# The last two contraction chunks of a recurrence as three fp16 passes

**Profiler page.** The page is one execution under the profiler, slowest core; times in us unless marked ns, Lnnn a source line. Parts: engine busy times, 40 slices in busy tenths (PEclk is TensorE's granted clock), DMA queues, the critical chain, the costliest instruction groups (busy, mean ns, idle before and its releaser), DMA issues.

```text
span 1150.4 us, 66320 instructions
## 1 busy us (share of the span) xinstructions
PE 1138.7 (99%) x29268; PEld 907.0 (79%) x29268; DVE 729.4 (63%) x2837; ACT 509.3 (44%) x1549; POOL 773.2 (67%) x637
## 2 busy tenths in 40 slices
PE   9999999999999999999999999999999999999997
PEld 5578888888888888888888888888888888888885
DVE  6866666666666666666666666666666666666553
ACT  2544434444444445444445444444444444444432
POOL 1777666777666777667777667777667776667741
PEclk9999999999999999999999999999999999999999
DMA  9422222222222222222222222222222222211111
GB/s 195 86 58 66 69 52 71 62 67 68 62 57 64 70 68 65 61 59 63 70 69 60 62 63 59 69 70 63 62 64 58 68 68 67 60 39 40 40 34 47
DMA packets 148911, 74.63 MB, mean 65 GB/s; under 512 B 15884, under 2 KB 147088, under 8 KB 148624
## 3 DMA queue, kind: packets, MB, share of 16 engines
q1 hardware_dynamic: 147672, 69.16, 24.5%
q10 hardware_dynamic: 952, 1.23, 0.5%
HBM read 36.77 MB, written 33.55 MB: 61 GB/s over the span
## 4 chain that ended last, share of the span: by engine, by line
PE 97%; DVE 1%; ACT 1%; POOL 1%; issue 0%; ACTq 0%; POOLq 0%
PE z L921 39%; PE xw_ps L845 29%; PE y_ps L845 28%; PE xw_ps L989 1%; DVE h_t L649 1%; ACT w_sb L346 0%; POOL x_t L433 0%; POOL wx_lo L427 0%; POOL x_lo L437 0%; ACT x_hi L360 0%; ACT x_s L363 0%; DVE xmax L531 0%; PE sum_ps L980 0%; DVE xwb L611 0%; ACT xwb_t L369 0%
## 5 line engine op out<-in xcount | busy, mean ns | idle before, releaser
L921 PE MATMUL z<-wh_sb,h_t 128*32 128x128 f32 x16384 | 555.2, 273 | 6.0 <-DVE h_t L649 5.5
L921 PEld LDWEIGHTS z<-wh_sb,h_t 128*32 128x32 f32 x16384 | 493.6, 110 | 75.4 <-issue 11.3
L649 DVE STREAM_TRANSPOSE h_t<-w_sb 128x64 f32<-128x64 f32 x1022 | 189.8, 224 | 403.1 <-ACT w_sb L346 403.1
L346 ACT ACTIVATE w_sb<-z 128x64 f32<-128x64 f32 x1024 | 173.6, 222 | 580.9 <-PE z L921 577.5
L437 POOL TENSOR_TENSOR x_lo<-x_s,x_hi 128x512 f16<-128x512 f32 x124 | 144.5, 1165 | 177.2 <-ACT x_s L363 177.2
L433 POOL TENSOR_TENSOR x_t<-yd,x_t 128x512 f32<-128x512 f32 x128 | 163.7, 1279 | 120.1 <-DVE yd L606 120.0
L845 PE MATMUL y_ps<-xs_hi,w_hi 128*32 128x512 f16 x2056 | 216.5, 379 | 0.0
L845 PE MATMUL xw_ps<-x_hi,wx_lo 128*32 128x512 f16 (+2 forms) x2048 | 214.7, 372 | 0.5 <-issue 0.5
L845 PE MATMUL xw_ps<-x_lo,wx_hi 128*32 128x512 f16 (+2 forms) x2048 | 214.6, 372 | 0.0
L845 PE MATMUL xw_ps<-x_hi,wx_hi 128*32 128x512 f16 (+2 forms) x2048 | 214.5, 372 | 0.0
L845 PE MATMUL y_ps<-xs_lo,w_hi 128*32 128x512 f16 x1984 | 211.3, 379 | 0.0
(11 more groups left out here) (84 smaller groups left out, 900.1 us busy)
## 6 DMA issues: line engine op xcount, KB each, us to landing
out_dram<-o_r SPq DMA_DIRECT2D x508, 64.0 KB, 1.8
x_in<-in_x_dram SPq DMA_DIRECT2D x448, 64.0 KB, 2.2
x_in<-in_x_dram SPq DMA_DIRECT2D x12, 256.0 KB, 6.3
x_in<-in_x_dram SPq DMA_DIRECT2D x8, 128.0 KB, 3.4
w_sb<-in_L_cond_weight_dram ACTq DMA_DIRECT2D x4, 256.0 KB, 6.2
wx_sb<-in_L_cond_Wx_dram SPq DMA_DIRECT2D x4, 256.0 KB, 7.3
wh_sb<-in_L_cond_Wh_dram SPq DMA_DIRECT2D x4, 256.0 KB, 5.9
out_dram<-o_r SPq DMA_DIRECT2D x3, 48.0 KB
```

The costliest lines, as they stand in the source:

```text
L346: nc.scalar.activation(h_rows(t // QT)[:, row + at:row + at + PW], z[t % 2][:, at:at + PW], ACT.Tanh).then_inc(h_done, 1)
L649: nc.vector.transpose(h_t[:, t, PC * part:PC * part + PC].rearrange("p c b -> p (c b)"), h_rows(t // QT)[:, row:row + PW]).then_inc(h_turn ...
L921: mm = nc.tensor.matmul(z[t % 2][G * j:G * j + G, 0:128], h_t[:, (t - 1) % STEPS, k], wh_sb[:, k, 128 * j:128 * j + 128], start=False, sto ...
```

**Old kernel.**

- median of three runs: 1152.08 us
- the profiled execution's own time / its span: 1152.47 / 1150.4 us
- TensorE busy (matmul): 1138.7 us, 99%
- VectorE, ScalarE, GpSimd busy: 63%, 44%, 67%
- chain that ended last, by engine: PE 97%, DVE 1%, ACT 1%, POOL 1%
- chain, largest lines: z L921 39%, xw_ps L845 29%, y_ps L845 28%
- tanh, 128x64 (L346): x1024, mean 222 ns
- transpose of h, 128x64 (L649): x1022, mean 224 ns
- granted TensorE clock: full in all 40 slices

**Reference program.**

```python
# x (32, 512, 512), cond (32, 512), weight, Wx, Wh (512, 512), b (512,), all fp32
ys = cond / sqrt(512)
d = rsqrt(einsum('bi,io->bo', ys * ys, weight * weight) + 1e-8)
x1 = x + einsum('bsi,io->bso', x * ys[:, None, :], weight) * d[:, None, :]
xw = einsum('btd,dh->bth', x1, Wx) + b
h = cond
for t in range(512):
    h = tanh(xw[:, t] + h @ Wh)
    out[:, t] = x1[:, t] + h
```

**Patch.** From block 3 on (PAIRED = 3), chunks 0 and 1 of the product stay fp32, with Wh scaled by a power of two (z_up). Chunks 2 and 3 become three fp16 passes each: h_hi x wh_hi, h_hi x wh_lo, h_lo x wh_hi. ScalarE makes h_hi from the transposed h after each tanh, VectorE makes h_lo from h_hi. Tanh takes z back by the scale z_down, and the bias and xw_down are scaled up to match. The power for Wh is found on VectorE in blocks 0 and 1, and the scaled and split Wh are made in block 2 on ScalarE and VectorE. On VectorE the maxima of a later block (max_step) move behind the transposes of h.

```diff
 X1_UP = 10
 XS_UP = 16.0
 P_MIN, P_MAX = 2.0 ** -100, 2.0 ** 126
+
+
+
+
+PAIRED = 3
+H_UP = 15
+WH_MIN = 2.0 ** -40
 EXPONENT = 0x7F800000
 
 
...
 
         def x1_rows(q):
             return cols(xs0[:, q])
+
+
+        def wh_up(k):
+            return w0_sq[:, k]
+
+
+        def split_at(n, t):
+            return STEPS * n + t - (STEPS * PAIRED - 1)
 
         block = ctx.enter_context(nc.Block())
 
...
                     after(act, o_summed, NQ * (n - 1) + t // QT + 1)
                 row = 128 * (t % QT)
                 for at in range(0, 128, PW):
-                    nc.scalar.activation(h_rows(t // QT)[:, row + at:row + at + PW], z[t % 2][:, at:at + PW], ACT.Tanh).then_inc(h_done, 1)
+                    if n < PAIRED:
+                        nc.scalar.activation(h_rows(t // QT)[:, row + at:row + at + PW], z[t % 2][:, at:at + PW],
+                                             ACT.Tanh).then_inc(h_done, 1)
+                    else:
+                        nc.scalar.activation(h_rows(t // QT)[:, row + at:row + at + PW], z[t % 2][:, at:at + PW],
+                                             ACT.Tanh, scale=z_down[:, 0:1]).then_inc(h_done, 1)
+
+            def h_high(n, t):
+                i = split_at(n, t)
+                act.wait_ge(h_turned, PARTS * (STEPS * n + t + 2))
+                nc.scalar.activation(h_hi[:, i % 2], h_t[:, t, NC - PC:NC], ACT.Copy, scale=2.0 ** H_UP).then_inc(h_hi_done, 1)
+
+            def scaled_wh(k):
+                if k == 0:
+
+                    act.wait_ge(wx_lo_done, NC)
+                    act.wait_ge(z_up_step, 3)
+                nc.scalar.activation(wh_up(k), wh_sb[:, k], ACT.Copy, scale=z_up[:, 0:1]).then_inc(wh_scaled, 1)
+
+            def high_wh(k):
+                act.wait_ge(w_up_done, 3)
+                nc.scalar.activation(wh_hi[:, k], wh_sb[:, NC - PC + k], ACT.Copy, scale=wup[:, 3:4]).then_inc(wh_hi_done, 1)
 
             def xs_high(m, c):
                 act.wait_ge(xs_scaled, NC * (m - 1) + c + 1)
...
                 size, held = size_of(m), x_block(m)
                 if c == 0:
                     act.wait_ge(xw_down_done, held)
-                nc.scalar.activation(xwb_t[:, c % 2, 0:size], xw_ps[c % 3][:, 0:size], ACT.Identity, bias=bias_t[:, c, 0:1],
+                biased = bias_s if m >= PAIRED else bias_t
+                nc.scalar.activation(xwb_t[:, c % 2, 0:size], xw_ps[c % 3][:, 0:size], ACT.Identity, bias=biased[:, c, 0:1],
                                      scale=xw_down[:, held % 2:held % 2 + 1]).then_inc(xwb_done, 1)
 
             def window(n):
                 ahead, nxt = n + 2, n + 1
                 for t in range(STEPS):
                     tanh(n, t)
+                    if split_at(n, t) >= 0 and (n, t) != (NB - 1, STEPS - 1):
+                        h_high(n, t)
+                    if n == PAIRED - 1 and t < PC:
+                        scaled_wh(t)
+                        high_wh(t)
                     if live(nxt) and t in (1, 3, 5, 7):
                         x1_high(nxt, t // 2)
                     if n == 0 and t in WX_AT:
...
                 nc.vector.tensor_scalar(x1_up[:, m % 2:m % 2 + 1].bitcast(I32), xp[:, :].bitcast(I32), -1.0,
                                         float((254 + X1_UP) << 23), ALU.mult, ALU.add).then_inc(x1_up_done, 1)
 
+            def top_wh(k):
+                if k == 0:
+                    dve.wait_ge(wh_in, NJ * DMA)
+                nc.vector.tensor_reduce(wtop_c[:, 3, k:k + 1], wh_sb[:, k], AXIS.X, ALU.max,
+                                        apply_absolute_value=True).then_inc(whtop_step, 1)
+
+            def z_ups():
+                dve.wait_ge(w_up_done, 3)
+                nc.vector.tensor_scalar(z_up[:, :], wup[:, 3:4], 2.0 ** H_UP, None, ALU.mult).then_inc(z_up_step, 1)
+                nc.vector.tensor_scalar(z_down[:, :], wp[:, 3:4], 2.0 ** -(W_UP + H_UP), None, ALU.mult).then_inc(z_up_step, 1)
+                dve.wait_ge(z_up_step, 2)
+                nc.vector.tensor_scalar(wpz[:, :], wp[:, 2:3], z_up[:, 0:1], None, ALU.mult).then_inc(z_up_step, 1)
+                nc.vector.tensor_scalar(bias_s[:, :, :].rearrange("p c b -> p (c b)"),
+                                        bias_t[:, :, :].rearrange("p c b -> p (c b)"), z_up[:, 0:1], None,
+                                        ALU.mult).then_inc(z_up_step, 1)
+
+            def low_wh(k):
+                dve.wait_ge(wh_hi_done, k + 1)
+                nc.vector.scalar_tensor_tensor(wh_lo[:, k], wh_sb[:, NC - PC + k], wup[:, 3:4], wh_hi[:, k],
+                                               ALU.mult, ALU.subtract).then_inc(wh_lo_done, 1)
+
+            def h_low(n, t):
+                i = split_at(n, t)
+                dve.wait_ge(h_hi_done, i + 1)
+                nc.vector.scalar_tensor_tensor(h_lo[:, i % 2], h_t[:, t, NC - PC:NC], 2.0 ** H_UP, h_hi[:, i % 2],
+                                               ALU.mult, ALU.subtract).then_inc(h_lo_done, 1)
+
             def xw_down_of(m):
                 if m == 1:
                     dve.wait_ge(wxtop_step, 5)
                 after(dve, xwb_done, NC * (m - 1))
-                nc.vector.tensor_scalar(xw_down[:, m % 2:m % 2 + 1], xp[:, :], wp[:, 2:3], 2.0 ** -(W_UP + X1_UP),
+                if m == PAIRED:
+                    dve.wait_ge(z_up_step, 4)
+                by = wpz[:, 0:1] if m >= PAIRED else wp[:, 2:3]
+                nc.vector.tensor_scalar(xw_down[:, m % 2:m % 2 + 1], xp[:, :], by, 2.0 ** -(W_UP + X1_UP),
                                         ALU.mult, ALU.mult).then_inc(xw_down_done, 1)
 
             def ys_scale(m):
...
                         seed(n, t + 1)
                     elif live(nxt):
                         seed(nxt, 0)
-                    if n > 0 and live(far):
+                    if 0 < n < PAIRED:
                         max_step(far, t)
                     if n == 0 and t >= HALF:
                         max_steps(far, 2 * (t - HALF))
...
                         row = 128 * (t % QT) + PW * part
                         nc.vector.transpose(h_t[:, t, PC * part:PC * part + PC].rearrange("p c b -> p (c b)"),
                                             h_rows(t // QT)[:, row:row + PW]).then_inc(h_turned, 1)
+                    if n >= PAIRED and live(far):
+                        max_step(far, t)
+                    if split_at(n, t) >= 0:
+                        h_low(n, t)
                     if live(nxt) and t in (0, 2, 4, 6):
                         scale_y(nxt, t // 2)
                     if live(ahead) and t in (1, 3, 5, 7):
...
                     if live(far) and t == 15:
                         top_fold(far)
 
+                    if n == 0 and 9 <= t < 9 + NC:
+                        top_wh(t - 9)
+                    if n == 0 and t == 13:
+                        top_turn(3, 4, whtop_step, NC)
+                    if n == 0 and t == 14:
+                        top_groups(3, 4, whtop_step, NC + 1)
+                    if n == 1 and t == 5:
+                        w_held(3, 4, whtop_step, 3, WH_MIN)
+                        w_power(3, 4, whtop_step, NC + 3)
+                    if n == 1 and t == 6:
+                        w_up(3, 4, whtop_step, NC + 4)
+                    if n == 1 and t == 7:
+                        z_ups()
+                    if n == PAIRED - 1 and t in (4, 5):
+                        low_wh(t - 4)
+
             nc.vector.memset(bias_r[:, :], 0.0).then_inc(bias_clear, 1)
             nc.vector.memset(table_probe[:, :], 0.0).then_inc(probe_clear, 1)
             nc.vector.memset(wtop_c[:, :, :], 0.0).then_inc(tops_clear, 1)
...
                 dve.wait_ge(step, count)
                 nc.vector.tensor_reduce(wtop[:, a:b], wtop_r[:, a:b], AXIS.X, ALU.max).then_inc(step, 1)
 
-            def w_held(a, b, step, summed):
+            def w_held(a, b, step, summed, least=P_MIN):
                 dve.wait_ge(wtop_summed, summed)
-                nc.vector.tensor_scalar(wheld[:, a:b], sum_ps[:, a:b], P_MIN, P_MAX, ALU.max, ALU.min).then_inc(step, 1)
+                nc.vector.tensor_scalar(wheld[:, a:b], sum_ps[:, a:b], least, P_MAX, ALU.max, ALU.min).then_inc(step, 1)
 
             def w_power(a, b, step, count):
                 dve.wait_ge(step, count)
...
                         mm.then_inc(xw_done, 1)
                     yield
 
+            def step_product(bank, h, w, last):
+                for j in range(NJ):
+                    mm = nc.tensor.matmul(bank[G * j:G * j + G, 0:128], h, w[:, 128 * j:128 * j + 128], start=False,
+                                          stop=last, skip_group_check=True)
+                return mm
+
             def chain(n, t):
+                if n == PAIRED and t == 0:
+                    pe.wait_ge(wh_scaled, PC)
                 pe.wait_ge(z_seeded, STEPS * n + t + 1)
                 if n == 0 and t == 0:
                     pe.wait_ge(wh_in, NJ * DMA)
-                for k in range(NC):
+
```

(44 more changed lines are left out.)

**Effect.** Run time went up by 6.1%.

The changed kernel takes 1222.69 us (median of three runs, 1222.38 to 1222.95). Against 1152.08 us before, that is 1.0614 times as long, with a 95% interval of 1.059 to 1.0638: 71 us slower, where 1105 us was forecast.

A forecast was written before the change was run, and what follows sets the result against it. The prediction took TensorE to bound the kernel where the change acts. From 1152 us it subtracted 49 for the shorter product and added 2 for scaling Wh and scattered stalls: 1105 us, range 1099 to 1117.

The forecast's parts named there:

- the product is bounded by TensorE and shrinks by 0.105 us a step: Steps of blocks 3 to 31: two fp32 chunks (0.435 us) become six fp16 passes (0.33 us), saving 49 us in all.
- h_lo lands about 0.6 us after tanh's transposes end: Splitting of h: h_lo ready near 1.25 us after tanh starts, transposes ending at 0.63, TensorE asking near 1.7; hidden.
- tanh stays as it was: Tanh on ScalarE: its 222 ns served for the estimates, with no added time for the new scale.
- ScalarE's fullest steps run up to 0.1 us late and this is hidden: ScalarE's 0.64 us idle loses about 0.55 to splitting and 0.1 to the shorter step; TensorE stops only beyond 0.4 late.
- the last block saves the same tenth in each step: Last block, bound by the latency of the chain: the shorter product saves the same tenth of a microsecond per step.
- The scaling of Wh, priced together with scattered stalls at 2 us: Block 2: two large extra activations in each of two steps, plus scattered stalls, add 2 us.
- The way in which it could end slower, short fp16 passes at 0.109 us each: Product on TensorE: passes no faster than fp32 groups, product 1.09 us, 0.22 more per step, kernel 1254 us; slower: chance 0.05.

**Why the prediction was wrong.**

**The main cause of the outcome is that the new VectorE instruction for h_lo, which reads two tensors from SBUF, stands still until a GpSimd instruction that runs at the time has ended.** Alone it takes 224 ns; in the changed kernel its mean is 539 ns and its longest 970 ns, 146 us of standing in 464 steps (250.1 us busy less 464 x 0.224), and TensorE needs its result to finish the step. Every one of the 366 that took over 240 ns ended 0.08 to 0.09 us after the GpSimd instruction that ran when it started, and all 70 that started with GpSimd idle took 224 to 227 ns. With one of its inputs taken from PSUM instead, it never took over 227 ns and the kernel went from 1222.7 to 1174.0 us. With the instruction left as it was, but another VectorE instruction (yd) moved ahead of it, so that it starts right behind a GpSimd instruction in four steps of each block, it took 1.3 us there and the kernel 1300.2 us.

This is what the Trainium skill states in "SBUF — State Buffer", section "Who interferes with whom": a VectorE instruction with two SBUF inputs contends with a GpSimd instruction that reads SBUF; the ports that the two share are an exclusive lock, and the order of issue decides which one is blocked. The traces here agree for the side that they show, VectorE coming second (0.96 us beside a GpSimd instruction that ends 0.09 us earlier, 0.23 us without one). That section also says that a VectorE instruction with at most one SBUF input, outside the two-port modes, does not contend with GpSimd, which the 227 ns confirm.

Point by point:

- **That the product is bounded by TensorE and shrinks by 0.105 us a step: right.** The product takes 0.77 us where it took 0.87, and fp16 passes of 128 columns follow each other every 0.055 us. With the splitting of h left out, undisturbed blocks took 33.1 us against 34.7, which is 16 x 0.1.
- **That h_lo lands about 0.6 us after tanh's transposes end: this step failed.** Forecast was 1.25 us after the start of tanh, 0.45 us before TensorE would ask for it. In a step of the second half of a block (tanh at 659.53) the transposes end 0.80 us, h_hi 1.10 and h_lo 2.09 us after the start of tanh, and TensorE waits 0.40 us for it. Its length was an estimate from the tanh's 222 ns on another engine, with nothing in the sum for what GpSimd was doing. GpSimd was 67% busy on the page before, in pieces of 1.2 to 1.3 us, much longer than the 0.45 us of slack that h_lo had. So one meeting can stop TensorE, and in steps 9 to 12 of a block GpSimd is busy 98% of the time: these steps took 2.46 to 2.48 us, not 2.065.
- **That tanh stays as it was: wrong by 90 ns for each half.** The new scale is read from SBUF (308 ns against 218 with a constant). This lies on the path from the product to the next, and on ScalarE. A constant scale saved 7.5 us in the changed kernel and 23.5 us once h_lo was free and yd went first, since h_lo otherwise just waits for the same GpSimd instruction longer (mean 626 ns). The Trainium skill, "ScalarE: Activation LUTs", section "What ACT_TABLE_LOAD costs", states about 93 ns for each operand of one value per partition. The 90 ns agree.
- **That ScalarE's fullest steps run up to 0.1 us late and this is hidden: mis-sized.** The sum had no longer tanh in it. From tanh to tanh, with h_lo free and yd first, ScalarE needs 0.52 us for tanh, 0.31 until the transposes end and 0.17 until the large activations start behind h_hi, and 1.22 for two of them: 2.22 us, over the 2.065 that TensorE needs, with no slack left to take it up. With the constant scale it was 2.07. In the changed kernel, h_lo and the moved maxima also hold yd back, so that ScalarE waits another 0.42 us for GpSimd's x_t and the step takes 2.75 us; but the next one then takes 1.8, and with h_lo free, putting yd first gave only 7.6 us, hardly more than the spread of the runs.
- **That the last block saves the same tenth in each step: wrong, and small.** The block before the last took 35.1 us against 31.4 in the old kernel, and the last one, from its first tanh to its last, 28.2 against 27.0. With the three repairs (below) they took 31.3 and 28.0, still no saving; why was not traced. The scaling of Wh, priced together with scattered stalls at 2 us, made block 2 only 0.1 us longer.
- **The way in which it could end slower, short fp16 passes at 0.109 us each: not it.** They ran at 0.055.
- **A cost that no term had.** In the kernels that come near TensorE's bound, TensorE stops for 0.2 to 1.1 us about every 4.5 to 5 us through some of the blocks, behind nothing that the profile shows as a wait. With the three repairs (h_lo with one SBUF input, yd first, constant scale) the kernel took 1142.9 us, 38 us over the forecast, though its undisturbed blocks took 33.3 us, within 0.3 of it. The old kernel had 0.5 us of such idle time in all, the one with the h_lo repair alone 17.6, the one with the three repairs 13.2. It isn't what made the changed kernel slower: that one had 2.2 us of it.

What these stops are, the traces show, though no run changed it. One DMA queue of the trace (q8) brings instructions in packets of 16 KB, one for every 127 matmuls and their weight loads. In the eight traces of this case, after the first 110 us, there are 177 stops of 0.15 us or more. Every one of them ends 1.2 to 1.7 us after such a packet has ended, though the packets come only every 4.2 to 5.0 us on the mean; and the 92 pairs of stops that follow one another within 5.4 us all lie 126 or 127 matmuls apart, which is one packet. So, as far as traces alone can show it, TensorE stood there for its next instructions. At the forecast's pace two steps, or one packet, take 4.13 us; the old kernel needed a packet every 4.9 us and had one such stop. Why the packets come too late in some blocks and in time in others stays open.

How the gap of 118 us between 1105 and 1222.7 us divides, one repair after the other: h_lo with one SBUF input 48.7 us, yd first 7.6, constant scale 23.5, and 37.8 us that remain. Of these, the 28 stops take about 19 us (20.1 us from the start of the matmul before to the start of the one after, less an estimated 0.05 for each as it would be without a stop). The 27 full blocks at 33.3 us instead of 33.1 make 5, and the last two blocks, which save nothing, about 4. The rest, about 9 us, was not traced further. The order of the repairs matters: the scale first gives 7.5, and yd first alone costs 77.5.

The kernels with h_lo from PSUM leave the low part of h out (h_lo holds z x 2^-28 - h instead), so 1174.0 and 1142.9 us are what the order and the waits cost, and not times of a finished kernel.

**What to carry to other kernels.**

Before a small VectorE instruction goes onto the critical path, count its SBUF inputs and look at what GpSimd does at that time: with two inputs, add the length of the longest GpSimd instruction to its time, not its mean. Give it one input from PSUM, which removed the wait here. Letting another engine do it, or keeping it clear of GpSimd's stretches, would be other ways; no run here tried them. And price an operand that moves from a constant to a tile, here 90 ns on each of two instructions in a loop of 2 us: an engine with little slack in its fullest steps has none for that. When TensorE has idle time without a visible wait, compare it with the instruction packets of the trace, and count instructions per microsecond as a price of splitting work into shorter passes.

**What the runs showed of the hardware.**

- A VectorE instruction of 224 ns with two SBUF inputs took 0.96 and 1.31 us beside GpSimd instructions of 1.28 and 1.26 us and ended 0.08 to 0.09 us after them, as did all 366 of its kind that took over 240 ns in the changed kernel. With one input in PSUM: 224 to 227 ns beside the same work.
- ScalarE's tanh of 128x64 took 308 ns with its scale read from SBUF and 218 ns with a constant scale.
- fp16 matmul passes of 128 columns, four groups of 32 weights each, kept 0.055 us from pass to pass with new weights for each, inside a chain that began in fp32 in the same PSUM bank.
- TensorE stopped without a visible wait for 0.2 to 1.1 us about every 4.5 to 5 us in some blocks and not in others. All 177 stops of 0.15 us or more in the eight traces, after the first 110 us, end 1.2 to 1.7 us after a 16 KB packet of the instruction queue has ended, and those that follow one another lie 126 or 127 matmuls apart. They add up to 0.5 us of idle time in the old kernel (a packet every 4.9 us), 2.2 in the changed one (every 4.6) and 13 to 22 in those with a packet every 4.2 to 4.4 us. The executions of these last spread by 7 to 21 us, where the old kernel's spread by at most 3.
